# Expert blocks: row targets made in their own block, weighted copies and W3's low part moved into VectorE's pauses

## The diff under test

The orders of three pieces of VectorE's program per expert block are changed. `row_targets` of block k moves from behind chunk 1 of block k (in the loop pass of block k-1) into the pause of chunk 3 of block k. `keep_rows` of block k-1 moves from between chunks 2 and 3 of block k into the pause of chunk 0 of block k+1. `out_weights_lo` of block k+1 moves from ahead of chunk 0 of block k+1 into the pause of its chunk 1. Programs of all other engines stay the same.

```diff
             def expert_block(k, s, old, ahead):
 
                 hidden(k, 2, (lambda: rows_lo(k + 1, 1 - s)) if ahead else None)
-                if old > 0:
+                hidden(k, 3, lambda: row_targets(k, s, old > 1))
+                if ahead:
+                    hidden(k + 1, 0, (lambda: keep_rows(k - 1, 1 - s, old >= 3)) if old > 0 else None)
+                    hidden(k + 1, 1, lambda: out_weights_lo(k + 1, 1 - s))
+                elif old > 0:
                     keep_rows(k - 1, 1 - s, old >= 3)
-                hidden(k, 3)
-                if ahead:
-                    out_weights_lo(k + 1, 1 - s)
-                    for i in range(2):
-                        hidden(k + 1, i)
-                    row_targets(k + 1, 1 - s, old > 0)
 
             def experts():
                 rows_lo(0, 0)
                 out_weights_lo(0, 0)
                 for i in range(2):
                     hidden(0, i)
-                row_targets(0, 0, False)
                 for k in range(4):
                     expert_block(k, k % 2, k, True)
```

## The computation

```python
def _L1_ffn_ref(x, Wg, W1, W2, W3):     # E = 8, TOP_K = 2, DIM = 256, HID = 512
    xf = x.reshape(-1, C)
    top_w, top_i = jax.lax.top_k(xf @ Wg, TOP_K)
    top_w = jax.nn.softmax(top_w, axis=-1)
    one_hot = jax.nn.one_hot(top_i, E, dtype=xf.dtype)
    combine = jnp.einsum('nk,nke->ne', top_w, one_hot)
    h = jnp.einsum('nc,ech->enh', xf, W1)
    g = jnp.einsum('nc,ech->enh', xf, W2)
    y = jnp.einsum('enh,ehc->enc', jax.nn.silu(h) * g, W3)
    return jnp.einsum('enc,ne->nc', y, combine).reshape(B, T, C)
```

## Baseline

| | before |
|---|---|
| time, median of 3 runs | 3183.18 us |
| the profiled execution: its own time | 3174.82 us |
| the profiled execution: its span | 3173.1 us |
| busy over the whole span: PE / DVE / ACT / POOL | 2828.0 / 2325.6 / 1977.3 / 1938.6 us |
| 2900 to 3000 us, among the expert blocks: PE / DVE / ACT / POOL | 91.36 / 64.54 / 60.08 / 70.91 us |
| the same stretch: granted TensorE clock, DMA share | 1.00, 0.63 |

### One profiled run, no edit

How to read it: one execution, slowest core, us unless ns; L and a number is a source line. 1 busy time by engine, 2 the same in 40 slices (tenths; PEclk the granted TensorE clock), 3 DMA queues, 4 the chain that set the end, 5 groups by cost and what they waited for, 6 DMA issues and landing times.

```text
span 3173.1 us, 57121 instructions
## 1 busy us (share of the span) xinstructions
PE 2828.0 (89%) x20504; PEld 2195.7 (69%) x20504; DVE 2325.6 (73%) x4314; ACT 1977.3 (62%) x2607; POOL 1938.6 (61%) x1380
## 2 busy tenths in 40 slices
PE   7999998999998999999999986988888885699993
PEld 4777776777776777776777764655555654688993
DVE  4788887888887888887888873576767765466665
ACT  4788875888875888876888861444443332456651
POOL 3999992999973999965999950111311312577772
PEclk9999999999999999999999997999899996799996
DMA  5999996999996999985998983001110001766665
GB/s 148 184 200 195 199 198 138 199 199 198 196 199 137 199 163 159 156 152 107 159 159 158 158 153 106 7 14 41 46 42 7 28 7 52 244 206 212 212 207 188
DMA packets 1211809, 454.49 MB, mean 143 GB/s; under 512 B 1076832, under 2 KB 1184376, under 8 KB 1211584
## 3 DMA queue, kind: packets, MB, share of 16 engines
q1 hardware_dynamic: 1203776, 431.62, 64.9%
q0 software_dynamic: 7808, 19.86, 1.8%
HBM read 113.22 MB, written 69.71 MB: 58 GB/s over the span
## 4 chain that ended last, share of the span: by engine, by line
POOLq 36%; POOL 16%; issue 16%; PE 16%; DVE 6%; DMA 4%; ACT 3%; DVEq 1%; SPq 1%; ACTq 0%
POOLq L657 18%; POOLq L652 11%; POOL work L651 5%; POOL split L663 5%; POOLq L670 4%; PE pv_bank L945 4%; DMA expert_results_scratch<-work,to_row 3%; PE score_c L957 3%; PE pv_bank L1002 2%; POOL split L724 2%; PE score_c L1019 2%; POOL pool_tick L639 1%; POOL expert_results_scratch L735 1%; POOLq L672 1%; PE score_a L905 1%
## 5 line engine op out<-in xcount | busy, mean ns | idle before, releaser
L849 PE MATMUL score_a<-split 128*128 128x512 f32 x2064 | 520.4, 401 | 21.7 <-POOL split L663 10.8
L849 PE MATMUL score_b<-split 128*128 128x512 f32 x2064 | 515.8, 399 | 16.4 <-POOL split L663 10.8
L849 PE MATMUL score_c<-split 128*128 128x512 f32 x2016 | 505.0, 400 | 18.7 <-POOL split L663 15.7
L651 POOL TENSOR_SCALAR work<-work,filt_h 128x1024 f32<-128x1024 f32 x180 | 512.5, 2847 | 10.2 <-issue 10.2
L849 PEld LDWEIGHTS score_a<-split 128*128 128x128 f32 x2064 | 377.5, 190 | 100.3 <-POOL split L663 12.9
L849 PEld LDWEIGHTS score_b<-split 128*128 128x128 f32 x2064 | 375.6, 188 | 92.4 <-POOL split L663 12.9
L705 POOL TENSOR_TENSOR work<-work,bqkvu_row 128x1024 f32<-128x1024 f32 x32 | 78.0, 2436 | 585.5 <-ACT work L1196 585.5
L849 PEld LDWEIGHTS score_c<-split 128*128 128x128 f32 x2016 | 367.4, 189 | 92.0 <-POOL split L663 17.8
L864 PEld LDWEIGHTS pv_bank<-V_head,arena 128*128 128x128 f16 x4096 | 227.1, 95 | 140.3 <-issue 134.5
L653 POOL TENSOR_TENSOR hT<-hT,work 128x1024 f32<-128x1024 f32 x128 | 306.3, 2393 | 14.1
L864 PE MATMUL pv_bank<-V_head,arena 128*128 128x49 bf16 x4096 | 282.0, 186 | 8.5 <-DMA arena<-work 8.4
(11 more groups left out here) (310 smaller groups left out, 6609.4 us busy)
## 6 DMA issues: line engine op xcount, KB each, us to landing
work<-in_L_ffn_W_dram SPq DMA_DIRECT2D x117, 512.0 KB, 4.4
routed_rows_scratch<-blank SPq DMA_DIRECT2D x288, 130.0 KB, 2.9
work<-routed_rows_scratch SPq DMA_DIRECT2D x39, 260.0 KB, 2.8
arena<-work SPq DMA_TRANSPOSE x512, 4.4
X<-in_L_attn_query_dram SPq DMA_DIRECT2D x8, 512.0 KB, 6.5
heads_scratch<-work SPq DMA_DIRECT2D x4, 1024.0 KB, 5.4
arena<-heads_scratch SPq DMA_DIRECT2D x8, 512.0 KB, 3.8
arena<-in_L_attn_query_dram SPq DMA_DIRECT2D x8, 512.0 KB, 7.4
```

The lines of the kernel that those rows point to most:

```text
L651: nc.gpsimd.tensor_scalar(tap, K_raw[:, c, t:t + S], filt_h[i][:, c, t:t + 1], None, ALU.mult)
L849: last = mm(scores[lt % 3][:, ks], w[:, c, q], k[i][:, c, ks], start=(c == 0 and w is Q_hi and k is Kt_hi), stop=(c == C - 1 and w is Q_lo))
```

## Timing with the edit

New time over old: 1.029, so slower.

| | before | changed |
|---|---|---|
| median | 3184.11 us (4 runs) | 3276.15 us (4 runs, 3262.60 to 3281.93) |
| ratio | | 1.029, 95% interval 1.0263 to 1.0317 |
| profiled execution: its own time / span | 3174.82 / 3173.1 us | 3280.39 / 3278.6 us |

The changed kernel is slower by 92 us; the forecast was 3230 us, so the direction holds and the size is about twice the forecast's (92 against 47 us). The stretch ahead of the expert blocks hardly changed: from 0 to 2700 us TensorE is busy for 2457.93 us before and 2461.32 us after.

The account below looks back on a forecast made before the run. The prediction took a new one-block loop through GpSimd as the bound: 7.9 plus 3.65 us, about 11.55 a block, 1.4 more. Over 35 steps that is 49 us, less a little: 3230 us, range 3207 to 3247.

Parts of the forecast that it names:

- The loop through the landing of the sent rows: Weighted copy, send, landing, row targets, chunk 2, low rows, next copy: paces today's 10.13 us block; the change breaks it.
- the stall: TensorE's 1.11 us a block for the low rows, after VectorE stands 1.58 us for the landing.
- low parts that come early enough: Strongest other side: W1's and W2's low parts in time, 1.11 us returned 35 times, about 3144 us; chance of faster 0.08.
- The loop through GpSimd: Copy behind chunk 0's product, GpSimd's send, then W1's and W2's low parts for the next chunk 0: about 11.55 us a block.
- GpSimd's own part of the step: The block less GpSimd's wait for the weighted copy: 10.13 - 79.5/36 = 7.9 us.
- its wait for the copy: GpSimd's wait in the new loop: first product to SiLU 1.73, SiLU 0.38, product 0.43, copy 0.86, handoffs 0.25: 3.65 us.
- TensorE's wait for the low parts of W1 and W2: Ahead of chunk 0 in the changed kernel, TensorE would wait over 2 us a block.
- The move of W3's low part lies off this loop: Moving W3's low part was held to lie outside the loop through GpSimd; no cost was given for it.

## Looking back

### Why the prediction had the direction right and half of the size

**The main cause.** The change makes the kernel slower by 2.9% (92 us) because the weighted copy, moved into the pause of chunk 0 of the next block, closes a loop through GpSimd of one block's length: weighted copy, send, low parts of W1 and W2, TensorE's chunk 0, SiLU, product, weighted copy. Taken by ratios to the kernel before, the change splits into three parts. The row targets' move alone gives 0.9861, a gain of 1.4% or 44 us (41 us between the medians). The weighted copies' move on top of it gives 1.0137, a loss of 2.8% or 87 us. W3's low part's move on top of both gives 1.029, a loss of 1.5% or 49 us. The shares hang on the order in which the moves are added: with W3's low part added ahead of the copies, it costs 25 us and the copies about 111 us. GpSimd makes one small operation, a tick, per block; the step from one tick to the next was 10.13 us before, 9.10 with the row targets alone, 11.45 with the copies as well, 12.89 with all three.

**The loop through the landing of the sent rows, forecast to be broken: right for the row targets' move, wrong for the whole change.** The prediction held that weighted copy, send, landing, row targets and next copy paced a block before, and that the change breaks this loop, as the row targets of block k ask for the landing of block k-2 only. With the row targets alone moved it was so: the steps fell by 1.03 us (the prediction had put the stall at 1.11), TensorE was busy for 100.00 us of 100, and the kernel took 3137.8 us. But with the copies moved too, the copy of block k-2 is made as late as chunk 0 of block k, and the row targets that ask for its landing stand in chunk 3 of that same block, ahead of the next copy. So a loop of one block's length through memory was still there. In the changed kernel the longer loop through GpSimd hid it: VectorE waited for a landing for 3.4 us in all from 2740 to 3200 us, where it had waited 45.1 us from 2740 to 3110. With GpSimd's low parts of W1 and W2 cut to half of the columns it set the pace again, at 10.20 us a step. That kernel took 3180.8 us, the time of the kernel before, and not the 3144 us that the prediction gave for low parts that come early enough. This error was not the one that moved the forecast, as the other loop was the longer.

**The loop through GpSimd, forecast at 11.55 us a block: the mechanism right, the sum near partly by luck.** With the row targets and the copies moved and W3's low part put back, the steps took 11.45 us and the kernel 3224.9 us, against 3230 forecast for the whole change. But GpSimd's own part of the step was 7.50 us and not 7.9, and its wait for the copy 3.95 us on average and not 3.65 (most were 3.65 to 3.73 us, the longest 4.86): two errors of opposite sign. In the changed kernel's 29 ordinary steps the two were 8.01 and 3.94 us, together 11.95. The wait there was 3.65 us in a block where TensorE ran at full speed, and 4.07 us in one where its matmuls went from 0.12 to 0.21 us apart in the middle of chunk 0, after TensorE had stood for 2.37 us. The granted clock was 1.00 from 2900 to 3000 us before and 0.88 after: part of the time between its two levels of 2.4 and 1.2 GHz was spent at the lower. TensorE's wait for the low parts of W1 and W2, forecast at over 2 us a block, was 2.1 us on average (55.7 us in 27 waits).

**The step that failed: "The move of W3's low part lies off this loop", priced at nought.** It costs 49 us on top of the other two. In its new place, behind chunk 1's product, VectorE's subtraction of W3 came just ahead of GpSimd's two subtractions for W1 and W2 in 14 of the 37 blocks of the loop. In eight of these it came ahead by 0.68 to 0.85 us, took 1.22 us, and GpSimd's pair was the one stretched (4.96 to 5.13 us where it was recorded whole, and not 4.72). In the other six it came ahead by 0.30 to 0.67 us and took 6.08 to 6.42 us, that is, the two of GpSimd and then its own, and TensorE stood for it (4.72 us in the block from 2916 us). These six steps took 17.4 us each and not 11.95: 33 of the 49 us.

The rest, about 15 us, is in the 29 ordinary steps, 11.95 against 11.45 us, and it lies in GpSimd's own part (8.01 against 7.50 us), not in its wait for the copy (3.94 against 3.95). Besides the stretched pairs, W3's low part lengthened GpSimd's sends: an issue of an indirect DMA that began while W3's low part ran ended 0.82 to 0.85 us behind it and took 1.23 to 1.95 us, where every other took 0.96 to 0.99. With W3's low part put back no issue began beside it, and none took longer than 0.99 us. In the kernel before W3's low part stood ahead of chunk 0, while GpSimd was sending. There it had held issues too (1.07 to 1.74 us), but none of its own instances within the loop was longer than 1.22 us.

The Trainium skill, "SBUF — State Buffer", section "SBUF: two separate sides", says that GpSimd and a VectorE operation with two inputs in SBUF share a port pair as an exclusive lock (against a GpSimd operation that reads SBUF): whichever starts first holds it for its whole instruction and the other fully blocks. The rows agree that one blocks and does not merely slow: W3's low part took 1.98 us when only the copies stood in their old place and 6.39 us in the block from 2916 us of the changed kernel, and ended 1.08 and 1.09 us behind the end of what GpSimd had been doing. On who blocks, the six long instances differ from that rule: VectorE's row starts first there, by 0.30 to 0.67 us, and VectorE is the one that waits, for two instructions of GpSimd. What decided it is not shown by any run.

The prediction looked for what each moved piece waits for and for who waits on it, but for W3's low part it did not ask what would run beside it on another engine at its new time. In the kernel before, the rows for that were there: GpSimd's pair ran from 2900.68 to 2905.45 us, and the product of chunk 1, behind which W3's low part was to go, at 2901.04 us.

### What to carry to other kernels

Before a piece of work is moved into another engine's pause, follow it forward through every engine that its output releases, in their program order: a piece of 0.86 us in an idle slot closed a loop of 11.5 us, because its consumer does other urgent work behind it. Where two ends of a loop are moved together, ask whether the loop is broken or only shifted: the wait for the landing went away with the row targets moved alone, and with the copies moved as well it was back as soon as the longer loop was shortened. Take a bundle of three moves apart: one gained 41 us, the next lost 87 on top of it and the third about 49 on top of both, and the first alone makes a kernel of 3137.8 us. (The copies' move and W3's were not run without the row targets'.) Then lay the moved operation over the timeline of the other engine that reads SBUF at that moment.

### What the runs showed of the hardware that was not expected

- VectorE's 128x1024 fp32 subtraction of two SBUF tiles took 1.22 us with no GpSimd subtraction beside it, 1.98 us when it was issued 1.5 us into the first of GpSimd's two (36 times, with only the copies in their old place), and 6.08 to 6.42 us when it was issued 0.30 to 0.67 us ahead of the first (six times, in the changed kernel). In the case of 1.98 us it got in between the two, in the other it had to wait for both, although they stand equally close in GpSimd's program.
- The same subtraction was not held by GpSimd's sends: in the kernel before and the changed one it began 0.31 to 0.88 us into the issue of an indirect DMA that is not followed at once by a subtraction, and took 1.21 to 1.22 us each time. The other way round it did hold them: in the kernel before, in the changed one and with the row targets alone moved, 73 issues of the 35 steps began while it ran, and every one ended 0.82 to 0.85 us behind it and took 1.09 to 1.98 us; the issues that did not took 0.96 to 0.99 us.
